# Cross-attention and mixture of experts: a shorter routing sequence, pairs three slots earlier, and gate_up as three fp32r products

### Which function is being tuned?

```python
def attn(x, context):                       # x after layernorm
    q = x @ Wq;  k = context @ Wk;  v = context @ Wv        # 8 heads of 64
    p = softmax(q k^T * 64 ** -0.5)
    return (p v) @ Wout + bout

def ffn(r):                                 # r = layernorm(x)
    probs = softmax(r @ W_router)           # 8 experts
    p2, idx = top_k(probs, 2);  p2 = p2 / (sum(p2) + 1e-8)
    expert_out[e] = (silu(r @ W_gate[e] + b_gate[e]) * (r @ W_up[e] + b_up[e])) @ W_out[e] + b_out[e]
    return sum of p2 * expert_out[idx]

x = x + attn(layernorm(x), ctx)
x = x + ffn(layernorm(x))
```

### What does the change do?

- Routing of tile t runs in the four slots from 4(t+1): the add of attention and the layernorm statistics in the first, normalization and transposes in the second, router and choice of experts in the third, ranks and row numbers in the fourth. The scatters start three slots earlier, the filling of pads likewise.
- Pairs start at slot 17 instead of 20, so there are 57 slots instead of 60.
- The eight exponentials and the weights of the two chosen experts are computed once for all tiles, near the end.
- Gate and up weights are split once into an fp32r part and an fp32r remainder (ScalarE rounds, GpSimd subtracts); the transposed rows are split per pair (ScalarE copies, VectorE subtracts). Each block's product becomes three fp32r matmuls instead of one fp32 matmul. Biases are loaded per expert.
- The buffer for reading results back shares memory with the attention matrix a_sb.

```diff
-    F0 = 5 * KT
+    F0 = 4 * KT + 1
...
-        y_in = sb("y_in", [P, 4, KT, 2, D])
+        y_in = a_sb[:, :, :, :, :].rearrange("p n b h j -> p (n b h j)").rearrange("p (n k a d) -> p n k a d", k=KT, a=2, d=D)
...
+            def load_bias(e):
+                sp.wait_ge(wgu_sem[e], 64)
+                sp.dma_start(wgu[D - 1:D, e, 0:M], bg[e:e + 1, :]).then_inc(wgu_sem[e], 16)
+                sp.dma_start(wgu[D - 1:D, e, M:2 * M], bu[e:e + 1, :]).then_inc(wgu_sem[e], 16)
...
# TensorE
+                if n >= 2 and T_USES[n - 2][0] == "r":
+                    pe.wait_ge(S["xlo_done"], T_USES[n - 2][1] + 1)
...
-                    mm(G_ps[i][:, :], xrT[:, j % 2, i * P:(i + 1) * P],
-                       wgu[:, bass.ds(expert[2 * j + i], 1), :].rearrange("p a m -> p (a m)"),
-                       start=True, stop=True).then_inc(S["gu_ready"], 1)
+                    mm(G_ps[i][:, :], x_lo, hi, start=True, stop=False)
+                    mm(G_ps[i][:, :], x_hi, lo, start=False, stop=False)
+                    mm(G_ps[i][:, :], x_hi, hi, start=False, stop=True).then_inc(S["gu_ready"], 1)
...
-                if k == 0 and 2 <= t <= NT + 1:
-                    router(t - 2)
-                if k == 2 and 2 <= t <= NT + 1:
-                    rank(t - 2)
+                if k == 2 and 1 <= t <= NT:
+                    router(t - 1)
+                if k == 3 and 1 <= t <= NT:
+                    rank(t - 1)
...
-                if k == 3 and 1 <= t <= NT:
+                if k == 1 and 1 <= t <= NT:
                     x2_T(t - 1)
...
# ScalarE
+                if k == 1 and 1 <= t <= NT:
+                    norm2(t - 1)
+                    x2T_evac(t - 1)
...
+                if 4 <= s < E + 4:
+                    round_weights(s - 4)
+                if s == SLOTS - KT:
+                    top_exp()
...
# GpSimd
-                if k == 1 and 1 <= t <= NT:
+                if k == 0 and 1 <= t <= NT:
                     ln2_pow(t - 1)
-                if k == 3 and t + 2 < NT:
+                if k == 1 and t + 2 < NT:
                     ln1_pow(t + 2)
-                if 2 <= s < E + 2:
-                    centre(s - 2)
-                if 0 <= s - 2 * KT - 2 < NT * KT:
-                    scatter(*divmod(s - 2 * KT - 2, KT))
+                if 3 <= s < E + 3:
+                    centre(s - 3)
+                if 5 <= s < E + 5:
+                    split(s - 5)
+                if 0 <= s - KT - 3 < NT * KT:
+                    scatter(*divmod(s - KT - 3, KT))
...
# VectorE
+            def rows_lo(j):
+                dve.wait_ge(S["T_done"], T_AT["r", j] + 1)
+                wait(dve, "gu_ready", 2 * (j - 1))
+                V.tensor_tensor(xrT_lo[:, j % 2, :], T_ps[T_AT["r", j] % 2][:, 0:2 * P], xrT_hi[:, j % 2, :].bitcast(F32), ALU.subtract
+                                ).then_inc(S["xlo_done"], 1)
...
-                if k == 0 and 2 <= t <= NT + 1:
-                    route_top(t - 2)
-                if k == 2 and 2 <= t <= NT + 1:
-                    slots(t - 2)
+                if 0 <= s - F0 < PAIRS:
+                    rows_lo(s - F0)
+                if k == 3 and 1 <= t <= NT:
+                    slots(t - 1)
                 if s < G:
                     sums(s)
                 if k == 0 and 1 <= t <= NT:
                     x1(t - 1)
-                if k == 1 and 2 <= t <= NT + 1:
-                    route_pick(t - 2)
-                if k == 1 and 1 <= t <= NT:
                     ln2(t - 1)
-                if k == 3 and t + 2 < NT:
+                if k == 1 and t + 2 < NT:
                     ln1(t + 2)
-                if k == 3 and 2 <= t <= NT + 1:
-                    route_w(t - 2)
-                if k == 3 and t - 2 in STEPS:
-                    table(t - 2)
+                if k == 2 and 1 <= t <= NT:
+                    route_top(t - 1)
+                    route_pick(t - 1)
+                if k == 3 and t - 1 in STEPS:
+                    table(t - 1)
+                if s == SLOTS - KT - 2:
+                    weights_d()
+                if s == SLOTS - 2:
+                    weights()
```

More of the change, by code:

```diff
@@ L100, in xattn_moe_kernel @@
         wgu = sb("wgu", [P, E, 2 * M])
-        wgu_last = sb("wgu_last", [P, E, 2 * M])
+        wgu_lo = sb("wgu_lo", [P, E, 2 * M], F32R)
+        wgu_hi = sb("wgu_hi", [P, E, 2 * M], F32R)
         wo = sb("wo", [P, E, MC, D])
@@ L127, in xattn_moe_kernel @@
         lg = sb("lg", [P, KT, E])
-        top = sb("top", [P, KT, 8])
+        top = sb("top", [P, NT, KT, 8])
         top_at = sb("top_at", [P, KT, 8], U32)
-        top_d = sb("top_d", [P, KT, 8])
-        top_e = sb("top_e", [P, KT, 8])
+        top_d = sb("top_d", [P, NT, KT, 8])
+        top_e = sb("top_e", [P, NT, KT, 8])
         oh = sb("oh", [P, KT, 2, E])
         sel = sb("sel", [P, 2, KT + 1, E], F32R)
[L134 to L137, removed]
+        den_a = sb("den_a", [P, NT, KT])
+        den_b = sb("den_b", [P, NT, KT])
+        den = sb("den", [P, NT, KT])
+        den_inv = sb("den_inv", [P, NT, KT])
         w_all = sb("w_all", [P, NT, KT, 2])
@@ L163, in xattn_moe_kernel @@
         xr = sb("xr", [P, NXR, 2, ROW])
-        xrT = sb("xrT", [P, 2, 2 * P])
+        xrT_hi = sb("xrT_hi", [P, 2, 2 * P], F32R)
+        xrT_lo = sb("xrT_lo", [P, 2, 2 * P], F32R)
         g_act = sb("g_act", [P, 2, M])
@@ L182, in xattn_moe_kernel @@
             "wq_loaded wk_loaded wv_loaded wout_loaded ctx_loaded bout_loaded wr_loaded wr_last_loaded "
-            "bias_loaded wo_loaded bo_loaded consts_ready ident_ready cmat_ready tri_ready base_ready sel_zero bout_split bout_moved0 bout_moved1 "
-            "wr_ready wgu_centred T_ready T_done "
+            "wo_loaded bo_loaded consts_ready ident_ready cmat_ready tri_ready base_ready sel_zero bout_split bout_moved0 bout_moved1 "
+            "wr_ready wgu_centred wgu_rounded wgu_split xlo_done T_ready T_done "
             "wq_T wk_T wv_T ctx_T0 ctx_T1 wqT_done wkT_done wvT_done ctxT_done0 ctxT_done1 m_folded m_done0 m_done1 n_folded n_done0 n_done1 "
@@ L188, in xattn_moe_kernel @@
             "ln2_step ln2_var ln2_pow ln2_nmr xn2_done xn2_copied0 xn2_copied1 id_ready id_next lg_ready "
-            "route_step top_ready top_exp sel_ready carry_done w_step rank_ready pos_done slot_ready lists_saved0 lists_saved1 "
+            "route_step top_ready top_exp oh_ready sel_ready carry_done w_step rank_ready pos_done slot_ready lists_saved0 lists_saved1 "
             "cnt_ready table_step table_ready pads_ready pad_rows_ready pads_saved "
@@ L211, in xattn_moe_kernel @@
             T_USES += [("x", t + 1)] if k == 2 and t + 1 < NT else []
-            T_USES += [("x2", t - 1)] if k == 3 and 1 <= t <= NT else []
+            T_USES += [("x2", t - 1)] if k == 1 and 1 <= t <= NT else []
             T_USES += [PIECE[s]] if s in PIECE else []
@@ L255, in load_expert @@
             def load_expert(e):
+                wgu_last = wgu_lo[:, e, :].bitcast(F32)
                 sp.dma_start(wgu[:, e, 0:M], Wg[e]).then_inc(wgu_sem[e], 16)
                 sp.dma_start(wgu[:, e, M:2 * M], Wu[e]).then_inc(wgu_sem[e], 16)
-                sp.dma_start(wgu_last[:, e, 0:M], Wg[e, D - 1:D, :].partition_broadcast(P)).then_inc(wgu_sem[e], 16)
-                sp.dma_start(wgu_last[:, e, M:2 * M], Wu[e, D - 1:D, :].partition_broadcast(P)).then_inc(wgu_sem[e], 16)
+                sp.dma_start(wgu_last[:, 0:M], Wg[e, D - 1:D, :].partition_broadcast(P)).then_inc(wgu_sem[e], 16)
+                sp.dma_start(wgu_last[:, M:2 * M], Wu[e, D - 1:D, :].partition_broadcast(P)).then_inc(wgu_sem[e], 16)
+            def load_bias(e):
+                sp.wait_ge(wgu_sem[e], 64)
+                sp.dma_start(wgu[D - 1:D, e, 0:M], bg[e:e + 1, :]).then_inc(wgu_sem[e], 16)
+                sp.dma_start(wgu[D - 1:D, e, M:2 * M], bu[e:e + 1, :]).then_inc(wgu_sem[e], 16)
             def copy_rows(t):
@@ L290, in _ @@
                     load_expert(s)
+                if 2 <= s < E + 2:
+                    load_bias(s - 2)
                 if k == 1 and t + 4 < NT:
@@ L300, in _ @@
                     sp.dma_start(lists[E * LIST:E * LIST + P, :], pad_rows[:, :]).then_inc(S["pads_saved"], 16)
-                    sp.wait_ge(S["wgu_centred"], E)
-                    sp.dma_start(wgu[D - 1:D, :, 0:M], bg.rearrange("(a e) m -> a e m", a=1)).then_inc(S["bias_loaded"], 16)
-                    sp.dma_start(wgu[D - 1:D, :, M:2 * M], bu.rearrange("(a e) m -> a e m", a=1)).then_inc(S["bias_loaded"], 16)
                 if k == 2 and 1 <= t <= NT:
@@ L307, in _ @@
                     move_b(t + 1)
-                if 0 <= s - (NT + 1) * KT - 2 < KT:
-                    fill_pads(2 * (s - (NT + 1) * KT - 2))
-                    fill_pads(2 * (s - (NT + 1) * KT - 2) + 1)
+                if 0 <= s - NT * KT - 3 < KT:
+                    fill_pads(2 * (s - NT * KT - 3))
+                    fill_pads(2 * (s - NT * KT - 3) + 1)
```

(82 more changed lines are left out.)

### What does the profiler show before the change?

How to read it: one execution, slowest core, us unless ns; L and a number is a source line. 1 busy time by engine, 2 the same in 40 slices (tenths; PEclk the granted TensorE clock), 3 DMA queues, 4 the chain that set the end, 5 groups by cost and what they waited for, 6 DMA issues and landing times.

```text
span 353.0 us, 6405 instructions
## 1 busy us (share of the span) xinstructions
PE 274.4 (78%) x1440; PEld 187.9 (53%) x1440; DVE 215.0 (61%) x828; ACT 170.5 (48%) x325; POOL 202.9 (57%) x239
## 2 busy tenths in 40 slices
PE   4987887988778779989998977989577999994000
PEld 4754564655456546655665755666354667663000
DVE  0436776878797893878587676574523233332396
ACT  2244546364533657975979655655133354542000
POOL 4102666486848756456876687777777546456000
PEclk9999999999999999999999999999899899998555
DMA  7008795825040431240252132141333332110696
GB/s 192 17 0 209 198 205 156 226 69 130 30 104 24 110 92 42 59 114 30 68 127 70 33 112 69 48 124 58 88 109 98 95 88 79 32 35 24 209 305 200
DMA packets 49257, 35.99 MB, mean 102 GB/s; under 512 B 6626, under 2 KB 46200, under 8 KB 49221
## 3 DMA queue, kind: packets, MB, share of 16 engines
q1 hardware_dynamic: 40644, 25.05, 27.8%
q0 software_dynamic: 4352, 8.43, 7.6%
q10 hardware_dynamic: 4224, 2.10, 2.0%
HBM read 18.15 MB, written 11.64 MB: 84 GB/s over the span
## 4 chain that ended last, share of the span: by engine, by line
PE 40%; DVE 19%; issue 10%; DMA 9%; ACT 8%; POOL 5%; SPq 5%; DVEq 2%; POOLq 0%; ACTq 0%
PE G_ps L487 9%; PE O_ps L403 6%; PE Y_ps L506 4%; PE S_ps L380 4%; PE T_ps L497 3%; PE T_ps L367 3%; PE T_ps L370 3%; DMA b_sb<-bs 3%; DVE x_all L987 3%; DVE x_all L982 2%; POOL expert_rows_scratch L722 2%; PE T_ps L477 2%; POOL token_rows_scratch L739 2%; DMA expert_rows_scratch<-xn_b,slot 2%; SPq L247 2%
## 5 line engine op out<-in xcount | busy, mean ns | idle before, releaser
L739 POOL DMA_INDIRECT token_rows_scratch<-y_sb,xr x72 | 71.2, 988 | 35.5 <-issue 19.6
L487 PE MATMUL G_ps<-wgu,xrT 128*128 x144 | 71.4, 620 | 0.0
L713 POOL TENSOR_TENSOR probs<-probs,r_inv 128x512 f32<-128x512 f32 x32 | 33.6, 1051 | 45.4 <-DVE r_inv L829 45.0
L938 DVE TENSOR_TENSOR h_sb<-G_ps,g_act 128x256 f32<-128x256 f32 x72 | 29.0, 422 | 41.5 <-ACT g_act L616 41.3
L403 PE MATMUL O_ps<-b_sb,pT 128*128 128x128 f32 x256 | 36.1, 284 | 12.0 <-ACT pT L576 12.0
L506 PEld LDWEIGHTS Y_ps<-wo,hT 128*128 128x128 f32 x288 | 37.2, 192 | 14.9 <-issue 14.2
L621 ACT COPY hT<-T_ps 128x512 f32<-128x512 f32 x36 | 21.0, 584 | 49.6 <-PE T_ps L497 49.6
L403 PEld LDWEIGHTS O_ps<-b_sb,pT 128*128 128x128 f32 x256 | 31.2, 191 | 21.3 <-ACT pT L576 16.4
L948 DVE TENSOR_TENSOR y_sb<-Y_ps,bo_all 128x128 f32<-128x128 f32 x72 | 17.7, 286 | 36.8 <-issue 28.7
L506 PE MATMUL Y_ps<-wo,hT 128*128 x288 | 38.1, 275 | 1.1 <-DVE y_sb L948 1.1
L722 POOL DMA_INDIRECT expert_rows_scratch<-xn_a,slot x32 | 32.8, 1024 | 6.6 <-issue 6.3
(11 more groups left out here) (140 smaller groups left out, 449.4 us busy)
## 6 DMA issues: line engine op xcount, KB each, us to landing
xr<-expert_rows_scratch SPq DMA_DIRECT2D x72, 64.5 KB, 1.9
b_sb<-bs SPq DMA_DIRECT2D x32, 128.0 KB
y_in<-token_rows_scratch SPq DMA_DIRECT2D x8, 512.0 KB, 5.1
x_all<-in_x_dram SPq DMA_DIRECT2D x8, 256.0 KB, 4.4
xn_b<-xn_a SPq DMA_DIRECT2D x8, 256.0 KB, 2.7
out_dram<-x_all ACTq DMA_DIRECT2D x8, 256.0 KB, 4.3
token_rows_scratch<-y_sb,xr POOLq DMA_INDIRECT x72
wgu<-in_L_ffn_W_gate_dram SPq DMA_DIRECT2D x8, 128.0 KB, 3.3
```

The lines of the kernel that those rows point to most:

```text
L487: mm(G_ps[i][:, :], xrT[:, j % 2, i * P:(i + 1) * P], wgu[:, bass.ds(expert[2 * j + i], 1), :].rearrange("p a m -> p (a m)"), start=True, ...
L713: gp.tensor_tensor(probs[:, g % 4, :, :], probs[:, g % 4, :, :], r_inv[:, g % 2, :].unsqueeze(2).to_broadcast([P, H, J]), ALU.mult).then_i ...
L739: gp.indirect_dma_start(results, bass.IndirectOffsetOnAxis(ap=xr[:, j % NXR, i, D:ROW].bitcast(U32), axis=0), y_sb[:, j % 3, i, :], None, ...
L938: V.tensor_tensor(h_sb[:, j % 2, i, :], G_ps[i][:, M:2 * M], g_act[:, i, :], ALU.mult).then_inc(S["h_done"], 1)
```

### What were the times without the change?

| | |
|---|---|
| median of 3 runs | 351.23 us (351.09 to 353.54) |
| profiled execution | 354.83 us, span of the trace 353.0 us |
| mean granted TensorE clock | 0.95 of full speed |
| busy, TensorE matmul / VectorE / ScalarE / GpSimd | 78% / 61% / 48% / 57% |
| chain that ended last | TensorE 40%, VectorE 19%, issue 10%, DMA 9%, ScalarE 8%, GpSimd 5% |

### What was expected?

POOL was taken to hold the pair-only slots; gate_up was credited where TensorE is in the chain. 351.2 + 6.3 - 15 - 9 + 4 + 3 + 2 = 342.5, given as 343 us; no range, but a slower case of 358 us.

### Faster or slower?

Slower: a run takes 9.2% more time than it did.

The change takes 383.96 us (median of 4, 382.91 to 386.22), before 352.38 us: ratio 1.092, 95% interval [1.084, 1.100]. It is slower by about 32 us.

The account below looks back on a forecast made before the run.

Parts of the forecast that it names:

- +3 us for waits: From attention's add to the transposes of normalized rows, about one slot instead of three on in-order engines: +3 us for waits.
- strongest way to slower: Add, statistics, power and normalization outlast a 5.8 us slot; TensorE stands 2.5 us in eight tiles: 17 us more, 358 us.
- Pairs three slots earlier: +6.3, then -15 us: Three attention slots gain pairs, 5.8 to 7.9 us each: +6.3 us; three POOL-held pair-only slots of 5.1 us fall away: -15.
- gate_up, -0.34 us a pair, -9 us: Six fp32r products, 1.38 us, replace 1.72 us of fp32 per pair; about 15 combined slots and 12 tail pairs: -9 us.
- +4 us on the weights' passes: Eight more POOL passes of about 1 us for splitting weights in early slots, while scatters start in slot 7: +4 us.
- +2 us for the router weights made at the end: An Exp and some small VectorE work in the tail, saving some small work per tile: +2 us.

### Why was the prediction wrong?

The forecast was 343 us, 8 us faster; measured were 384 us, 32 us slower. The main cause is the routing in four slots. With routing and the first pair put back into their old slots, and everything else of the change kept, the kernel took 353.8 us, 1.002 of before [0.996, 1.008], against 1.092 [1.084, 1.100] for the change. With the pairs alone put back to slot 20 it stayed at 1.081 [1.068, 1.095]. So it is the order of the routing steps, together with the scatters, the filling of pads and the layernorm of later tiles, which moved along with them and were not taken apart. Part of the loss arises only where this order meets the split gate_up, as told below.

**The step that failed: "+3 us for waits" from squeezing the routing.** The forecast saw that one slot instead of three was left, on engines that run their code in order, and put 3 us on it. A step that comes to its turn before what it needs is ready stops everything behind it on its engine. By the traces the attention part, from the start to the last group's softmax, became 45 us longer (tiles are counted from 0 to 7 below); the sum had +8 for it (6.3 for combined slots, 4 for the weights, 3 for waits, less 5 for the shorter gate_up). From VectorE's first reduction on, TensorE's idle time in this part rose by 18 us (25.1 to 43.2) and its busy time by 32 us (149.8 to 181.4), at a mean granted clock of 0.89 instead of 1.00. The busy time holds three more pairs, put there by the earlier start. Three further things are seen; their shares of the 45 us were not taken apart.

*The wait itself, 15.7 us, of which 13.7 up to the last group.* From attention's add to the transposes of normalized rows there is now one slot. The steps on VectorE (add 0.7, statistics about 1.5), POOL (1.0 and 0.2) and ScalarE (1.6) come to 5.0 us, and they queue besides. In tile 1 the normalized rows were ready 5.9 us after the attention product, while TensorE was through its other work after 4.4 us. In tile 6 it was 10.8 against 8.0 us: ScalarE came to the normalization 5.5 us after POOL's product was done, because the next group's exp and the pair's silu stand ahead of it in its code. TensorE stood 2.0 us on average in each of eight tiles. The forecast's strongest way to slower had named just this, with 2.5 us a tile and 358 us (its own sum, 342.5 and 17, gives 359.5); it put no price on what follows the wait.

*The clock behind the wait, 8 us shown and more by estimate.* After a wait of 1.6 us the records show the lower of TensorE's two levels, 1.2 GHz instead of 2.4: four transposes took 1.11 us instead of 0.66, a piece 1.91 instead of 1.03. From 80 to 120 us the mean granted clock was 0.75, where before it was 1.00. That an idle TensorE falls to half rate is what the Trainium skill states in "TensorE: Matmul & The Clock Gate", Part 1, and the trace agrees in the level: from 100 to 110 us the granted clock was 0.50. Filling the wait with needless transposes brought the ratio from 1.092 to 1.069, about 8 us, and most of the transposes behind it back to full speed. But the mean granted clock from 20 to 120 us came back only from 0.83 to 0.91. An estimate for the whole: 224.5 us at 0.89 in the change's trace lack 25 us of full-speed clock. In six of the seven tiles ahead of the last group the clock in the 4 us behind the wait was 0.50 to 0.59, and the tile lost 5 to 12 us; in the one where it stayed at 1.00, after a wait of 1.31 us, the loss was 1 us. Not every fall has this wait ahead of it: in tile 3 the clock fell at about 97 us, 5 us before it, after TensorE had waited 1.7 us for VectorE, which had come late from the table of blocks.

*Other steps now share a slot.* One slot more between normalization and transposes removed that wait, and brought the ratio to 1.044 [1.034, 1.054], not to 1. In tiles 1 to 3 it still lost 14 us; there TensorE waited 7.2 us for POOL's product of the attention probabilities, which it did not wait for before. In tiles 5 to 7 it still lost 13 us: VectorE has the add, the statistics and, for some slots, the table of blocks ahead of the product of a pair's hidden rows, and TensorE waits for that product (7.5 us in these tiles in the change, 6.9 us with the slot more, 1.9 us before). The granted clock stayed below before, 0.95 and 0.94 in the two stretches of 100 us from 20 us on. That these waits and this clock are the cause of what stays is read from the trace; no run moved the statistics or the scatters alone.

**"Pairs three slots earlier: +6.3, then -15 us": a third of the saving, and a larger cost.** With pairs from slot 20 instead of 17, all else as changed, the part behind the last group was longer by 5 us only, and tile 5 shorter by 11. The forecast gave all of the saving in the pair-only slots to the earlier pairs. With the pairs at slot 20 and routing in four slots that stretch was already 9 us shorter than before (145.8 against 154.5 us), 2.8 of them there with the old slots and the split gate_up too; the rest came with the earlier routing and scatters. The 6.3 itself was misread: the last of the four slots read as "without pairs" already held the first pair's gate_up. The three ahead of it took 5.0 to 5.3 us, which makes about +8.

**"gate_up, -0.34 us a pair, -9 us": right per pair, wrong in place.** A pair of the tail went from 3.53 to about 3.2 us, and each fp32r product holds the chain for 0.23 us, as estimated. In the slots shared with attention it is worth 1 us of the 5 it was given: with the old slots, tiles 5 to 7 took 81.9 us instead of 82.9, though TensorE had looked like their limit with 90% busy (from 120 to 200 us before). What the tail gains (2.8 us behind the last group), the splitting takes again in tile 3 (23.9 instead of 19.7 us), and the kernel with old slots and split gate_up is as long as before.

**The splitting of weights and rows meets the routing.** The forecast put +4 us on the weights' passes beside the earlier scatters. With gate_up in fp32 and routing in four slots the ratio was 1.049 [1.028, 1.069] instead of 1.092, so beside the squeezed routing the split work costs about 4%, some 15 us; with the old slots it costs nothing that can be measured, and with one slot more no difference is clear either (1.037 by two runs without it, 1.044 [1.034, 1.054] with it). The parts can't be added. In one place the trace shows a small VectorE operation held up beside the splitting (told of below), but with the pairs back at slot 20 and with the wait filled that operation took 0.21 us throughout and the ratios were still 1.081 and 1.069, so it doesn't carry that cost by itself. What does, and why the cost vanishes with one slot more, stays open. No run took the +2 us for the router weights made at the end by itself.

### What carries over to other kernels?

When a pipeline is squeezed, write down the chain from each step to the next one in another engine's order of code, with durations, and compare it with the slot: what is longer stops an in-order engine, and all that stands behind it, and the engine that starts again may do so at a lower clock, as TensorE did here in six of seven tiles. Test the new order of steps by itself before other changes ride on it: here a gain of 0.3 us a pair was real in the tail and invisible under a loss of some 45 us, and in the old order too it made the kernel no shorter. A busy share of 90% doesn't show that an engine sets a slot's length; here a cheaper product left the slots as long as they were.

### What was unexpected of the hardware?

In one place a small VectorE operation was held up while POOL worked. The timeline after, of VectorE's table and POOL:

```profile
88.17 0.96 POOL L742 DMA_INDIRECT expert_rows_scratch<-xn_b,slot  x1 [0.30 <-issue]
88.48 3.03 DVE L943 TENSOR_TENSOR c_prod<-upto,avail 1x64 f32<-1x64 f32 x1
89.16 1.05 POOL L733 TENSOR_TENSOR probs<-probs,r_inv 128x512 f32<-128x512 f32 x1
90.16 1.26 POOL L752 TENSOR_TENSOR wgu_lo<-wgu,wgu_hi 128x512 fp32r<-128x512 f32 x1
91.59 1.01 POOL L742 DMA_INDIRECT expert_rows_scratch<-xn_a,slot  x1 [0.17 <-issue]
```

A product of 64 elements in one partition took 3.03 us, where it otherwise takes 0.21, and ended (91.51) just after the two POOL passes that ran without a gap (91.42). The Trainium skill, "GPSIMD Engine Reference", Specifications, says that GpSimd shares its SBUF interfaces with VectorE, with contention for VectorE instructions with two SBUF inputs; this one has two, and the trace agrees in this place. It wasn't tried by itself. Such operations are not new: in the kernel before, a product of 128x32 (sel) took up to 1.60 us, where at its shortest it took 0.19.

TensorE came back at half clock after a wait of 1.61 us in tile 1, and at full clock after one of 1.31 us in tile 4. The length of the wait doesn't decide it alone: in the kernel with pairs from slot 20 the clock stayed at 1.00 in the 4 us behind waits of 1.70, 1.71 and 2.78 us, the last of which was

```profile
151.63 0.66 PE L422 MATMUL T_ps<-ident,xn_a 128*128 128x128 f32 x4 [2.78 <-ACT xn_a L609]
```

and behind a wait of 2.79 us in a later tile it was 0.50. Why they differ wasn't tried.
